# Second-layer feed-forward in single full-precision products, and everything from the first layer's channel mix to the third layer's setup in one order over chunks

### Which function is being tuned?

```python
for block in (L0_attn, L0_ffn, L1_attn, L1_ffn, ...):      # eight blocks
    x = x + layernorm(block(layernorm(x)))
# end of L0_attn (channel mix): h = ln2(x), hx = h shifted by one token
xk, xr = h * f_tmk + hx * (1 - f_tmk), h * f_tmr + hx * (1 - f_tmr)
x = x + sigmoid(xr @ f_rw.T) * (square(relu(xk @ f_kw.T)) @ f_vw.T)
# L0_ffn: 64 inner features, 16 hidden values each (8 matrices of 128 rows)
s = x @ Win + bin_;  h = relu(s[..., None] * W1 + b1)
out = (einsum('btmh,mh->btm', h, W2) + b2) @ Wout + bout
# L1_attn, setup: q, k, gate, a running log-sum-exp of k, rotations of q and k
q = silu(x @ wq).reshape(b, n, H, hd);  k = (x @ wk).reshape(b, n, H, hd)
z = cumlogsumexp(concat([0, k]), axis=1);  log_f = z[:, :-1] - z[:, 1:];  k = exp(k - z[:, 1:])
q, k = concat([q * c, q * s_]), concat([k * c, k * s_]);  gate = x @ wg1 @ wg2
S = exp(log_f) * S + k * v   # a scan over tokens, then o = q . S
```

### Which lines change?

The second block's output weights are centred over their columns when they are set up, so that the separate centring product falls away, and its hidden tiles go into one fp32 product each, with no split. From the channel mix to the third block's setup the four engines work through lists that are interleaved over chunks, with single PSUM banks taken in turn. ScalarE's sigmoid of q becomes an exponential, a logarithm and an exponential. The two gate weights are multiplied with each other first. The decays of the chunks 1 to 3 go from VectorE to ScalarE. The second layer norm inside the first block is also taken chunk by chunk.

```diff
-CENTRED = (2, 4, 6)
+CENTRED = (1, 2, 4, 6)
+
+ROOTS = [("post", 0, 0), ("pre", 1, 0), ("post", 0, 1), ("pre", 1, 1), ("post", 0, 2), ("post", 1, 0),
+         ("pre", 1, 2), ("pre", 2, 0), ("post", 0, 3), ("pre", 1, 3), ("post", 1, 1), ("pre", 2, 1),
+         ("post", 1, 2), ("pre", 2, 2), ("post", 1, 3), ("pre", 2, 3)]
...
+FR_BANKS = (0, 1, 2, 5)
+FK_BANKS = (4, 3)
+FV_BANK, NAM_S_BANK, CENTRE_BANK = 0, 1, 7
+ROOT_BANKS = (5, 6)
+NAM_BANKS = (2, 3, 4, 0)
+Q_BANKS = (7, 1)
...
 
@@ -250,8 +266,9 @@
...
-                if layer >= 2:
-
-                    sp.wait_ge(s["centred"], CHUNKS * (layer + 1))
+                if layer == 2:
+                    sp.wait_ge(s["centred"], CHUNKS * 3)
+                if layer == 3:
+                    sp.wait_ge(s["nam_used"], CHUNKS * 8)
+                if layer >= 4:
+
+                    sp.wait_ge(s["centred"], CHUNKS * layer)
...
+            def fk(c, m):
+
+                i = 4 * c + m
+                pe.wait_ge(s["mix_ready"], c + 1)
+                if i == 1:
+                    pe.wait_ge(s["rstd_ready"], NORM["ln2"] * CHUNKS + 4)
+                if i >= 2:
+                    pe.wait_ge(s["relu_ready"], i - 1)
+                mm(ps[:, FK_BANKS[i % 2], :], W(0, "fkw", m * 128, m * 128 + 128), G(2, c)).then_inc(s["fk_bank"], 1)
+
...
-                    three_passes(ps[:, 4 + c, :], [w[:, j * 128:(j + 1) * 128] for w in nam_w], nam_parts(j),
-                                 j == 0, j == 7).then_inc(s["nam_used"], 1)
-            boundary(1)
-
-
-            pe.wait_ge(s["w_loaded"], 48)
-            for c in range(CHUNKS):
-                h(2, c)
-                mm(ps[:, c, :], W(2, "wk"), H(c)).then_inc(s["k_bank2"], 1)
...
+            def var(kind, layer, c):
+
+                k = root(kind, layer, c)
+                pe.wait_ge(s[f"sq_{kind}{layer}"], c + 1)
+                if k >= 2:
...
+            def nam(c, first, end):
+
+                if c == 0:
...
+                    pe.wait_ge(s["nam_relu"], 8 * c + j + 1)
+                    mm(ps[:, NAM_BANKS[c], :], nam_wout[j], nam_hidden(j), j == 0, j == 7)                        .then_inc(s["nam_used"], 1)
...
+            for m in range(4):
+                fk(0, m)
+            fr(0)
+            fr(1)
+            fk(1, 0)
+            fk(1, 1)
...
+            fr(3)
...
+            fk(1, 2)
+            centre0(0)
+            fk(1, 3)
+            fk(2, 0)
+            var("post", 0, 0)
+            fk(2, 1)
+            fv(1)
...
+            centre0(1)
+            fk(3, 0)
+            fk(3, 1)
+            nam_s(0)
+            fk(3, 2)
+            fv(2)
...
+            centre0(2)
+            var("pre", 1, 1)
+            fk(3, 3)
+            var("post", 0, 2)
+            var("post", 1, 0)
+            nam_s(1)
+            fv(3)
+            var("pre", 1, 2)
+            nam(1, 0, 4)
+            centre0(3)
+            var("pre", 2, 0)
+            nam(1, 4, 8)
+            nam_s(2)
+            var("post", 0, 3)
...
+            q_of_h(2)
+            gate_of_h(1)
+            var("pre", 2, 3)
+            gate_of_h(2)
+            k_of_h(3)
+            q_of_h(3)
+            gate_of_h(3)
...
+            def square1(c):
...
+                f(sq[:, cols(c)], ps[:, NAM_BANKS[c], :], ACT.Square, bias=nam_bout).then_inc(s["sq_post1"], 1)
+
+            def rstd_at(kind, layer, c):
+
+                k = root(kind, layer, c)
+                act.wait_ge(s["root_bank"], k + 1)
+                f(rstd[:, cols(c)], ps[:, ROOT_BANKS[k % 2], :], ACT.Ln, bias=eps5).then_inc(s["root_read"], 1)
+                act.wait_ge(s["root_read"], k + 1)
+                f(rstd[:, cols(c)], rstd[:, cols(c)], ACT.Exp, scale=-0.5).then_inc(s["root_ready"], 1)
...
+            def hidden(c, first, end):
...
-                for j in range(8):
+                for j in range(first, end):
                     if c:
-                        act.wait_ge(s[nam_lo_of(j)], 4 * (c - 1) + j // 2 + 1)
-                    f(nam_hidden(j), ps[:, c, :], ACT.Relu,
+                        act.wait_ge(s["nam_used"], 8 * (c - 1) + j + 1)
+                    f(nam_hidden(j), ps[:, NAM_S_BANK, :], ACT.Relu,
...
+            def sigmoid_q(c):
+
+                act.wait_ge(s["qc_ready"], c + 1)
+                chain(f(G(5, c), G(5, c), ACT.Exp, scale=-1.0))
+                chain.wait()
+                chain(f(G(5, c), G(5, c), ACT.Ln, bias=one))
+                chain.wait()
+                f(G(5, c), G(5, c), ACT.Exp, scale=-1.0).then_inc(s["sigq_ready"], 1)
...
+
+            for m in range(4):
+                relu(0, m)
...
+            use_log_exp()
...
+            relu(1, 2)
+            square0(0)
+            relu(1, 3)
+            relu(2, 0)
+            rstd_at("post", 0, 0)
+            relu(2, 1)
+            relu(2, 2)
+            rstd_at("pre", 1, 0)
+            relu(2, 3)
...
+            hidden(0, 0, 4)
+            relu(3, 2)
+            hidden(0, 4, 8)
+            rstd_at("post", 0, 1)
+            square0(2)
+            square1(0)
+            rstd_at("pre", 1, 1)
+            relu(3, 3)
+            rstd_at("post", 0, 2)
+            rstd_at("post", 1, 0)
+            hidden(1, 0, 8)
+            rstd_at("pre", 1, 2)
+            square0(3)
+            rstd_at("pre", 2, 0)
...
+            exps(2)
+            sigmoid_q(2)
+            copy_k(3)
+            one_over_s(2)
+            sigmoid_q(3)
+            exps(3)
+            one_over_s(3)
+            for c in range(CHUNKS):
+                act.wait_ge(s["g2_bank"], c + 1)
+                f(G(12, c), ps[:, NAM_BANKS[c], :], ACT.Sigmoid).then_inc(s["gate_ready"], 1)
+            use_log_exp()
+            act.wait_ge(s["gate_ready"], CHUNKS)
+            for c in range(1, CHUNKS):
+                act.wait_ge(s["kr_ready"], c + 1)
+                f(fast_decay(c), G(4, c), ACT.Identity, scale=-1.0, bias=one).then_inc(s["decay2_ready"], 1)
...
+            def less_maximum(c):
+
+                pool.wait_ge(s["m_ready"], c + 1)
+                pool.wait_ge(s["k2_ready"], c + 1)
+                pv.tensor_tensor(tmp[:, cols(c)], G(1, c, 0), G(1, c, 1), ALU.subtract)
+                pv.tensor_tensor(G(4, c), G(0, c), G(1, c, 1), ALU.subtract).then_inc(s["md_ready"], 1)
...
+            square_x(0, 0)
+            square_x(0, 1)
+            square_x(0, 2)
+            square_x(1, 0)
+            square_x(0, 3)
+            less_maximum(0)
+            rotate_q(0)
+            square_x(1, 1)
+            square_x(1, 2)
+            less_maximum(1)
+            rotate_q(1)
+            square_x(1, 3)
+            less_maximum(2)
+            less_maximum(3)
+            rotate_q(2)
+            rotate_q(3)
...
-                if layer == 1:
-                    for c in range(CHUNKS):
-                        for j in range(1, 8, 2):
-                            hi, lo = nam_parts(j)
-                            pool.wait_ge(s["nam_hi"], 4 * c + j // 2 + 1)
-                            pv.tensor_tensor(lo, nam_hidden(j), hi.bitcast(F32), ALU.subtract)\
-                                .then_inc(s["nam_lo_pool"], 1)
...
+            dve.wait_ge(s["w_loaded"], 32)
+            chain(v.tensor_reduce(nam_row_mean, W(1, "wout"), AX_X, ALU.add))
...
+            chain(v.tensor_scalar(nam_row_mean, nam_row_mean, 1.0 / P, None, ALU.mult))
...
+            chain(v.tensor_scalar(nam_wout_centred, W(1, "wout"), nam_row_mean, None, ALU.subtract))
+            chain.wait()
+            v.scalar_tensor_tensor(nam_b1, W(1, "w1"), W(1, "bin"), W(1, "b1"), ALU.mult, ALU.add)
+            for j in range(8):
+                last = v.tensor_scalar(nam_wout[j], nam_wout_centred, W(1, "w2", j, j + 1), None, ALU.mult)
+            last.then_inc(s["setup_done"], 1)
...
+            def add_normed(layer, c):
+
+                dve.wait_ge(s["root_ready"], root("post", layer, c) + 1)
+                if layer == 0:
+                    chain(tt(tmp[:, cols(c)], ps[:, CENTRE_BANK, :], rstd[:, cols(c)]))
+                else:
+                    chain(v.scalar_tensor_tensor(tmp[:, cols(c)], ps[:, NAM_BANKS[c], :], nam_bout,
+                                                 rstd[:, cols(c)], ALU.add, ALU.mult))
                 chain.wait()
-                tt(y[:, cols(c)], G(5, c), tmp[:, cols(c)], ALU.add).then_inc(s["y_ready"], 1)
...
-            dve.wait_ge(s["w_loaded"], 32)
-            v.scalar_tensor_tensor(nam_b1, W(1, "w1"), W(1, "bin"), W(1, "b1"), ALU.mult, ALU.add)
-            for j in range(8):
-                last = v.tensor_scalar(nam_wout[j], W(1, "wout"), W(1, "w2", j, j + 1), None, ALU.mult)
-            chain(last)
-            chain.wait()
-            chain(v.tensor_copy(nam_w[0], derived(1, 0, 1024)))
-            chain.wait()
-            tt(nam_w[1], derived(1, 0, 1024), nam_w[0].bitcast(F32), ALU.subtract).then_inc(s["nam_setup"], 1)
...
-            for c in range(CHUNKS):
-                for j in range(8):
...
```

(281 more changed lines are left out.)

254 lines of the change are left out of this document (119 added, 135 removed).

### Where does the old version spend its time?

How to read it: one execution, slowest core, us unless ns; L and a number is a source line. 1 busy time by engine, 2 the same in 40 slices (tenths; PEclk the granted TensorE clock), 3 DMA queues, 4 the chain that set the end, 5 groups by cost and what they waited for, 6 DMA issues and landing times.

```text
span 1214.5 us, 11589 instructions
## 1 busy us (share of the span) xinstructions
PE 971.9 (80%) x3048; PEld 556.8 (46%) x3048; DVE 887.9 (73%) x1190; ACT 655.1 (54%) x1183; POOL 668.7 (55%) x464
## 2 busy tenths in 40 slices
PE   6769787488779973599999999876768777775896
PEld 3324342133236622488888888532323233333784
DVE  4975886999967459366666666588999998735564
ACT  5843758200064482355656555778666575362555
POOL 3030466599920042277777777503998898632672
PEclk9979899599999996799999999988899898998899
DMA  2000300000020000466676666200000000001661
GB/s 74 1 0 0 115 1 16 0 0 1 0 61 1 13 4 7 100 158 147 141 158 145 148 154 139 56 0 1 0 0 1 0 1 0 1 13 40 142 145 35
DMA packets 18645, 61.29 MB, mean 50 GB/s; under 512 B 2560, under 2 KB 12416, under 8 KB 12800
## 3 DMA queue, kind: packets, MB, share of 16 engines
q1 hardware_dynamic: 18608, 60.86, 21.4%
HBM read 59.15 MB, written 1.70 MB: 50 GB/s over the span
## 4 chain that ended last, share of the span: by engine, by line
PE 45%; DVE 28%; POOL 10%; issue 8%; ACT 6%; DMA 2%; SPq 0%; POOLq 0%; DVEq 0%; ACTq 0%
PE ps L386 44%; POOL g L1223 6%; DVE g L1251 4%; DVE g L1475 3%; ACT g L798 2%; ACT rstd L798 2%; DVE resid L1251 2%; DVE tmp L1251 2%; DVE parts L1406 2%; DVE parts L1251 2%; DVE y L1726 2%; DVE g L1682 1%; POOL sq L1115 1%; POOL rstd L1232 1%; DMA g<-coef_scratch 1%
## 5 line engine op out<-in xcount | busy, mean ns | idle before, releaser
L386 PE MATMUL ps<-parts 128*128 128x512 f32 x1800 | 443.1, 404 | 38.8 <-DVE g L1251 13.4
L386 PEld LDWEIGHTS ps<-parts 128*128 128x128 f32 x1800 | 340.9, 192 | 140.2 <-DVE parts L1251 17.6
L1158 POOL TENSOR_TENSOR parts<-g,parts 128x512 fp32r<-128x512 f32 x168 | 217.8, 1297 | 156.8 <-ACT parts L798 152.8
L798 ACT ACTIVATE g<-ps 128x512 f32<-128x512 f32 (+2 forms) x302 | 178.6, 596 | 204.7 <-PE ps L386 176.0
L1251 DVE TENSOR_TENSOR ps<-g,ps 128x512 f32<-128x512 f32 x168 | 116.9, 696 | 110.4 <-PE ps L386 88.5
L386 PE MATMUL ps<-g,arena 128*128 128x512 f32 (+1 forms) x328 | 160.6, 631 | 40.8 <-POOL g L1210 18.0
L1223 POOL TENSOR_TENSOR g<-g 128x1024 f32<-128x1024 f32 x64 | 148.9, 2356 | 50.6 <-DVE g L1251 50.6
L1115 POOL TENSOR_TENSOR sq<-resid 128x512 f32<-128x512 f32 x32 | 36.0, 1125 | 199.5 <-DVE resid L1251 184.8
L798 ACT ACTIVATE parts<-g 128x512 fp32r<-128x512 f32 (+2 forms) x252 | 126.3, 533 | 36.2 <-DVE g L1251 19.2
L1251 DVE TENSOR_TENSOR g<-ps,g 128x512 f32<-128x512 f32 (+1 forms) x164 | 115.5, 704 | 40.9 <-DMA g<-coef_scratch 17.3
L386 PEld LDWEIGHTS ps<-g,arena 128*128 128x128 f32 (+1 forms) x328 | 62.5, 198 | 135.4 <-issue 61.5
(11 more groups left out here) (176 smaller groups left out, 1155.5 us busy)
## 6 DMA issues: line engine op xcount, KB each, us to landing
g<-coef_scratch SPq DMA_DIRECT2D x80, 512.0 KB, 6.2
g<-in_moe_dram SPq DMA_DIRECT2D x42, 192.0 KB, 4.9
g<-in_rope_dram SPq DMA_DIRECT2D x1, 2048.0 KB, 8.7
arena<-in_weights_dram SPq DMA_DIRECT2D x1, 1348.5 KB, 6.0
arena<-in_weights_dram SPq DMA_DIRECT2D x1, 1028.5 KB, 5.7
g<-in_x_dram SPq DMA_DIRECT2D x4, 256.0 KB, 4.2
out_dram<-g SPq DMA_DIRECT2D x4, 256.0 KB, 2.5
arena<-in_weights_dram SPq DMA_DIRECT2D x1, 838.0 KB, 7.3
```

The source lines that it names most:

```text
L386: return nc.tensor.matmul(o, lhsT, rhs, start=start, stop=stop, **kw)
L798: return nc.scalar.activation(o, i, func, **kw)
L1158: pv.tensor_tensor(hid_lo[:, cols(c)], g[:, 6, (c % 2) * N:(c % 2 + 1) * N], hid_hi[:, cols(c)].bitcast(F32), ALU.subtract).then_inc(s["hl ...
```

### How long did it take before?

| | |
|---|---|
| median of three runs | 1216.22 us (1215.32 to 1217.8) |
| the profiled execution, its own time | 1216.37 us |
| span of the profile | 1214.5 us |
| mean granted TensorE clock, share of full | 0.928 |
| busy: TensorE / its weight loads | 971.9 / 556.8 us |
| busy: VectorE / ScalarE / GpSimd | 887.9 / 655.1 / 668.7 us |

### What was predicted before the run?

The prediction took ScalarE's in-order list as the fullest engine, 70 to 75% busy, making the stretch 110 us instead of 149. It summed 1216 - 39 - 2 to "say 1177 us", between 1161 and 1195.

### Faster or slower?

The kernel now needs 2.2% less time.

The changed kernel takes 1190.01 us (1189.36 to 1191.1, four runs) against 1217.01 us for the kernel before on the same chips: a ratio of 0.978, 95% interval 0.9764 to 0.9797. That is 27 us less. It lies inside the predicted range of 1161 to 1195 us and 13 us above the predicted 1177.

What follows compares the result with a forecast made beforehand.

Steps and rivals of the forecast that it cites:

- VectorE bounded the middle: From 140 to 180 us VectorE, splitting hidden tiles, was taken as the limit, busy 36.77 of 40 us.
- The price of a product: In the second block's output step, 32 fp32 products were to cost 0.46 us each, about 15 us.
- ScalarE's list sets the length: From channel mix to third block's scans, ScalarE was to be fullest: 80 us of work, TensorE about 45 us.
- The length of the stretch: First channel-mix product to third block's first scans: 110 us instead of 149, with ScalarE 70 to 75% busy.
- The earlier layer norm: The first block's second layer norm, done earlier, was to give about 2 us more.
- The sum: The whole kernel's time was added up as 1216 - 39 - 2, say 1177 us.
- The last chunk's way: From the last chunk's hidden tiles to rotated k: some 25 us of dependent steps.
- The clock as a way to a slower end: Misfitting orders idle TensorE, its clock halves: stretch 155 us, time 1222 us; chance of slower 0.03.
- No change behind the scans: The scans behind the rearranged stretch were to stay unchanged.

### Why the prediction had the right direction, and why 13 us were missing

**The main cause of the measured 27 us** has two parts of about the same size. The first is that the second layer's hidden tiles are no longer split on VectorE. With single fp32 products and weights centred ahead, but all chunks still step by step, the kernel took 1204.14 us against 1217.78: 13.6 us. The second is that the steps no longer wait for all chunks, which brings the other 13 us or so: by the traces some 4 us from the first layer's layer norm taken chunk by chunk, and some 11 us from the interleaved lists behind it. The lists put TensorE's products of one step into the waits of another. From 82 to 140 us TensorE is busy all 58 us now. Before, it had 48.44 us in that stretch, all of them behind 84 us:

```profile
84.00:140.00 56.00, 48.44 (x102) 20.05 (x103) 34.13 (x55) 26.98 (x44) 4.59 (x5) 0.93 0.17 62
```

**That VectorE bounded the middle** was right. VectorE was busy 36.77 of the 40 us from 140 to 180 us, and with its splits gone, the chunks still step by step, TensorE's 32 products ran in 27.7 us in one piece.

**The price of a product was the step that failed.** The prediction put the 32 fp32 products at 0.46 us each, 15 us, and TensorE's whole list at about 45 us. It took 0.46 from a row of 72 matmul instructions with 33.0 us, and read each instruction as a product. An fp32 product of 512 columns is two instructions. It costs 0.86 us, so the 32 take 27.7 us, and the list of some 110 products is about 95 us at full clock, an estimate from 110 x 0.86. TensorE, and not ScalarE, is then the fullest engine. The count was at hand: the channel mix has 36 such products in that stretch, and the row says 72.

**That ScalarE's list sets the length** failed with it. The sum was sound: the 32 tiles took 22.1 us, and the engine was busy some 84 us from 82 to 207 us, against 80 predicted. But it was not the limit at the front. With 5.65 us of copies added to it there, TensorE's next products began at 144.89 us in place of 145.02. With most columns of 24 of the 32 hidden products left out, so that TensorE's rows for them were 14 us shorter while the other engines kept their work, the kernel took 1180.71 us, 10 us less. The forecast had those products 13 us too cheap, so this price alone is worth most of the 13 us that were missing. ScalarE would have been the limit soon after: in that run it was busy 19.09 of the 20 us from 120 to 140 us.

**The length of the stretch** from the first channel-mix product to the scans was put at 110 us. It is 127.3, from 79.41 to 206.72 us, and in the first 62 of them TensorE works without a gap. TensorE is busy 105 us of it, at a mean granted clock of 0.92. ScalarE is busy 84 us, 66% where the forecast had 70 to 75%, and VectorE, which was to have about as much, 72 us.

**The earlier layer norm** was put at 2 us. It was mis-sized the other way. The first channel-mix product starts 5.2 us earlier, of which 0.9 are there already at 64 us, ahead of that layer norm, and some 4 are its own.

**The sum** does not add up as written: 1216 - 39 - 2 is 1175 and not 1177. The stretch came out 17 us longer than forecast and the start 3 us earlier. That is 14 of the 15 us between 1175 and the outcome, and the kernel before was timed at 1 us more than when the forecast was made. That the total came as near as 13 us, and lies inside the range, is in part luck, as these errors partly cancel.

**The last chunk's way** from its hidden tiles to the rotated k was put at 25 us. From the end of those tiles at 166.0 us to the scans at 206.7 us it is 41. In part it is longer because its steps stand in fixed lists behind other chunks' work. In the changed kernel's timeline of TensorE the averaging product whose input GpSimd finished at 182.1 us starts at 184.96, behind six instructions that began at 179.70:

```profile
179.70 5.46 PE L407 MATMUL ps<-normed,arena 128*128 128x512 f32 x6 [3.22 <-DVE normed L1540]
184.96 1.37 PE L407 MATMUL ps<-sq,const 128*128 128x512 f32 x2
```

```profile
181.00:186.00 5.00, 5.00 (x7) 1.90 (x7) 3.55 (x4) 0.60 (x1) 3.26 (x3) 0.54 0.01 3
```

Six instructions are 2.6 us at full clock. They take 5.46 here: TensorE had stood idle for 3.22 us before them, and the granted clock is 0.54 from 181 to 186 us, which is the lower level (1.2 GHz) for nearly all of that time. That such queueing and the clock make up the tail's 16 us more is argued from the trace and not shown. No run took the tail's order apart, so how much they cost, and whether the steps alone would have taken 25 us, stays open.

**The clock as a way to a slower end** was named, with 1222 us if it came with misfitting orders. It came in small. In the kernel with 12 more ScalarE copies it fell behind two gaps of TensorE, and that execution lost 3 us. In the changed kernel itself, unread products in the two gaps took 2.3 us off the 61.7 us from the first gap's end to the scans. At the front the clock stayed at 0.99, while TensorE was busy all the time. What the lower clock costs in the last 30 us was not measured apart.

**No change behind the scans** was right: 26.7 us earlier at 206.7 us are 26.9 us at the end.

### What carries over to other kernels?

Count the matmul instructions of a row against the products in the source before pricing one; here an fp32 product was two. When a stretch is rearranged into a pipeline, sum every engine's list at that price, since the engine that was idle half the time behind barriers may be the full one without them. And the steps of a chain at the end of a pipeline also wait behind other work in their engines' lists, so its length is better taken from the order than from the steps alone; here 25 us of steps became 41.

### What did the runs show of the hardware that was not expected?

A gap of TensorE that hardly changes can cost very different times. Behind its idle time from 141 to 145 us the same eight instructions took 3.90 us in one execution and 5.39 us in another, at a granted clock of 0.79 and 0.50 from 146 to 151 us. This is more than the 6 us of added ScalarE work cost at the front, 0.2 us at most, and it fits the runs of the kernel with 12 more ScalarE copies: three took 1193.59 to 1194.28 us with a mean clock of 0.928, and one 1188.5 us with 0.934. With unread products in the gaps the clock stayed at 1.00 in both places. The Trainium skill (TensorE: Matmul & The Clock Gate, section Part 1: The HAM clock gate) says that "the default state is throttled, and activity releases the throttle"; the traces agree as far as they go. In the kernel with the 12 copies the clock was lower behind both gaps, and in the kernels with filled gaps it was 1.00 in both places. But in the changed kernel it was lower behind the first gap alone: behind the second one, as long as with the copies (2.65 us), it was 1.00 from 166 to 171 us, and why is open.
